# First strip's second-layer input transposed on TensorE, row sums of two strips taken later, bias addition and normalisation swapped, ternary weights loaded in two halves

### Which function is being tuned?

```python
def reference(x, W, b, weight):
    # layer norm without gain or shift, eps 1e-5
    f = einsum('bsd,hd->bsh', layernorm(x), W) + b
    e = einsum('bih,bjh->bij', f, f) + distance_bias   # clip(|i-j|, 0, 10) * 0.01
    x = x + einsum('bij,bjh->bih', softmax(e), f)
    scale = maximum(mean(abs(weight)), 1e-5)
    w_ternary = clip(round(weight / scale), -1, 1)
    return x + einsum('bsi,oi->bso', layernorm(x), w_ternary * scale)
```

### What was edited?

- `ln2_apply` of the strip before now stands ahead of `copy_row` and `sub` on VectorE; `sub` of strip 3 stands after the first half of strip 1's output, and on ScalarE the `rstd` comes before the next load.
- The first strip's `ln2` is transposed by TensorE (`o_pack`, 8 transposes at product 10 of strip 2) and copied out of PSUM by ScalarE (`o_pack_out`) instead of a DMA transpose.
- `lsum` of strips 2 and 3 stands at product 26 instead of 6.
- The ternary weights `wqT` are loaded in two halves of 1 MB: the upper one by the sync queue ahead of `load(1)`, the lower one by GpSimd's queue after all scores are stored.

```diff
--- before.py
+++ after.py
@@ -253,6 +253,7 @@
         d_ft = [sem(f"d_ft{i}") for i in range(2)]
         d_qs = [sem(f"d_qs{i}") for i in range(2)]
         d_wq = sem("d_wq")
+        d_wq0 = sem("d_wq0")
         d_row = [sem(f"d_row{i}") for i in range(3)]
         d_col = [sem(f"d_col{i}") for i in range(3)]
         d_res = [sem(f"d_res{i}") for i in range(2)]
@@ -273,15 +274,15 @@
                 "fold", "ng", "tmp", "sub", "l", "rl", "o1", "l2", "fin",
                 "tot", "scale", "lt", "wq", "mc")]
 
-        a_ln, a_rs, a_te, a_fT, a_er, a_abs, a_row, a_col, a_pk = [
+        a_ln, a_rs, a_te, a_fT, a_er, a_abs, a_row, a_col, a_pk, a_op = [
             sem("a_" + n) for n in (
                 "ln", "rs", "te", "fT", "er", "abs", "row", "col",
-                "pk")]
-
-        p_tr, p_fT, p_er, p_fold, p_mr, p_tot, p_l, p_av, p_ff, p_pk = [
+                "pk", "op")]
+
+        p_tr, p_fT, p_er, p_fold, p_mr, p_tot, p_l, p_av, p_ff, p_pk, p_op = [
             sem("p_" + n) for n in (
                 "tr", "fT", "er", "fold", "mr", "tot", "l", "av", "ff",
-                "pk")]
+                "pk", "op")]
 
 
         def x_slot(s):
@@ -321,6 +322,10 @@
 
         def two_no(t):
             return 16 * (t // 2 + 1)
+
+        def l2_no(t):
+
+            return 16 * (t // 2 + t % 2)
 
         def pt_no(t):
 
@@ -407,8 +412,11 @@
                 eng.wait_ge(a_col, t)
                 if t == 1:
                     for i in newest(N_SC - 1):
-                        if SLOT[i] < 4:
-                            eng.wait_ge(d_er[SLOT[i]], er_no(i))
+                        eng.wait_ge(d_er[SLOT[i]], er_no(i))
+                    for i in range(2):
+                        eng.wait_ge(d_qs[i], two_no(NH - 2 + i))
+                    eng.dma_start(wqT[:, 0:4 * D],
+                                  wq_d[:, 0:4 * D]).then_inc(d_wq0, 16)
                     eng.wait_ge(v_cm, len(CM_NO))
                 else:
                     eng.wait_ge(p_l, t - 1)
@@ -689,8 +697,10 @@
             def ln2_apply(t):
                 n = NST + t
                 eng.wait_ge(a_rs, n + 1)
-                if t >= 1:
-                    eng.wait_ge(d_l2[(t - 1) % 2], two_no(t - 1))
+                if t == 1:
+                    eng.wait_ge(p_op, 1)
+                elif t >= 2:
+                    eng.wait_ge(d_l2[(t - 1) % 2], l2_no(t - 1))
                 eng.tensor_scalar(ln2[:, :], out1[t % 3][:, :],
                                   col(MV + 2 * (n % 2)), col(RSTD + n % 2),
                                   ALU.subtract, ALU.mult).then_inc(v_l2, 1)
@@ -718,13 +728,16 @@
                 ln2_stats(t - 1, 1)
                 if t + 3 < NST:
                     spread_negm(t + 3)
-                if t + 2 < NST:
+                ln2_apply(t - 1)
+                if 2 <= t < LAST - 1:
                     copy_row(t + 2)
                     sub(t + 2)
-                ln2_apply(t - 1)
                 rl(t)
                 out1_half(t, 0)
                 ln2_stats(t, 0)
+                if t == 1:
+                    copy_row(3)
+                    sub(3)
                 if 2 <= t < LAST:
                     final(t - 2, 0)
                     final(t - 2, 1)
@@ -783,6 +796,11 @@
                 eng.copy(pT[1][:, a:a + n],
                          bank[4 + k % 2][:, :].bitcast(BF16)[:, 0:n]).then_inc(
                              a_pk, 1)
+
+            def o_pack_out():
+                eng.wait_ge(p_op, 1)
+                eng.copy(ln2T[0][:, :],
+                         bank[4][:, :].bitcast(BF16)).then_inc(a_op, 1)
 
             def project(u, h):
                 i = PIDX[(u, h)]
@@ -926,10 +944,12 @@
             for t in range(NST):
                 if 2 <= t + 1 < NST:
                     exp_col(t + 1)
+                if t == 2:
+                    o_pack_out()
+                if t >= 1:
+                    rstd(NST + t - 1)
                 if t + 4 < NST:
                     load(eng, t + 4)
-                if t >= 1:
-                    rstd(NST + t - 1)
                 if t + 2 < NST:
                     exp_row(t + 2)
             rstd(NST + LAST)
@@ -1038,6 +1058,16 @@
                     if j == b - 1:
                         inst.then_inc(p_pk, 1)
 
+            def o_pack():
+
+                eng.wait_ge(v_l2, 1)
+                tb = bank[4][:, :].bitcast(BF16)
+                for j in range(NH):
+                    inst = eng.transpose(tb[:, j * P:(j + 1) * P],
+                                         ln2[:, j * P:(j + 1) * P], idb[:, :])
+                    if j == NH - 1:
+                        inst.then_inc(p_op, 1)
+
             def negm_rows(t):
                 eng.wait_ge(v_tmp, t)
                 if t == 1:
@@ -1061,10 +1091,13 @@
                     if nb == 0:
                         if t == LAST:
                             eng.wait_ge(a_te, len(TSEQ))
+                        elif t == 0:
+                            eng.wait_ge(a_op, 1)
                         else:
-                            eng.wait_ge(d_l2[t % 2], two_no(t))
+                            eng.wait_ge(d_l2[t % 2], l2_no(t))
                     if t == 0:
                         eng.wait_ge(d_wq, 16)
+                        eng.wait_ge(d_wq0, 16)
                     else:
                         eng.wait_ge(v_fin, half_no(t - 1, nb))
                     if (t, nb) == (LAST, 1):
@@ -1161,6 +1194,11 @@
                         elif (nb, pos) == (0, 6):
                             if t + 2 < NST:
                                 negm_rows(t + 2)
+                            if t not in (2, 3):
+                                lsum(t)
+                        elif t == 2 and (nb, pos) == (0, 10):
+                            o_pack()
+                        elif t in (2, 3) and (nb, pos) == (0, 26):
                             lsum(t)
                         if t == 0 and (nb, pos) in P_PACK_IN:
                             p_pack(P_PACK_IN[nb, pos])
@@ -1302,6 +1340,10 @@
                         q_store(k)
                         if k + 2 < NH:
                             ft_load(NH + k + 2)
+            for k in range(2):
+                eng.wait_ge(d_qs[k], two_no(NH - 2 + k))
+            eng.wait_ge(p_fT, len(PSEQ))
+            eng.dma_start(wqT[:, 4 * D:], wq_d[:, 4 * D:]).then_inc(d_wq, 16)
             load(eng, 1)
             ptrans(0)
             for t in range(2, 4):
@@ -1309,16 +1351,10 @@
             for t in range(NST):
                 if 2 <= t + 1 < NST:
                     ptrans(t + 1)
-                if t == 1:
-                    for k in range(2):
-                        eng.wait_ge(d_qs[k], two_no(NH - 2 + k))
-                    for i in newest(N_SC - 1):
-                        eng.wait_ge(d_er[SLOT[i]], er_no(i))
-                    eng.dma_start(wqT[:, :], wq_d[:, :]).then_inc(d_wq, 16)
+                if t >= 2:
+                    ln2_trans(t - 1)
                 if 2 <= t + 1 < NST:
                     res_load(t + 1)
-                if t >= 1:
-                    ln2_trans(t - 1)
                 if t >= 2:
                     out_store(t - 2)
             out_store(LAST - 1)
```

### What did one profiled run look like?

How to read it: one execution, slowest core, us unless ns; L and a number is a source line. 1 busy time by engine, 2 the same in 40 slices (tenths; PEclk the granted TensorE clock), 3 DMA queues, 4 the chain that set the end, 5 groups by cost and what they waited for, 6 DMA issues and landing times.

```text
span 952.6 us, 15153 instructions; the slowest of 8 cores (940.0 to 952.6 us)
## 1 busy us (share of the span) xinstructions
PE 924.3 (97%) x4643; PEld 450.8 (47%) x4643; DVE 577.8 (61%) x910; ACT 311.3 (33%) x477; POOL 286.2 (30%) x306
## 2 busy tenths in 40 slices
PE   7999999999999999759999999999999999999998
PEld 6764444444444455324444444444444444444443
DVE  5677687978784775634545535636546556566433
ACT  3645554333433344311232222223133123132110
POOL 5112131223131221530330532533434334334220
PEclk9999999999999999979999999999999999999999
DMA  8589999999777669997889999999989979978332
GB/s 271 200 249 208 263 288 222 281 231 274 170 207 163 179 173 266 293 174 200 217 259 196 186 284 182 200 285 224 241 204 245 230 202 246 243 187 198 101 83 73
DMA packets 254623, 204.79 MB, mean 215 GB/s; under 512 B 162000, under 2 KB 226128, under 8 KB 252496
## 3 DMA queue, kind: packets, MB, share of 16 engines
q1 hardware_dynamic: 183472, 109.44, 52.6%
q10 hardware_dynamic: 60032, 58.72, 22.4%
q0 software_dynamic: 11040, 35.66, 11.4%
HBM read 111.22 MB, written 53.48 MB: 173 GB/s over the span
## 4 chain that ended last, share of the span: by engine, by line
PE 89%; DMA 6%; SPq 2%; DVE 1%; issue 1%; ACT 0%; DVEq 0%; ACTq 0%
PE pb L1172 43%; PE pb L1000 22%; PE pb L983 12%; PE pb L1073 11%; DMA eB<-escr 3%; DMA ln2T<-ln 2%; SPq L361 1%; DMA xb<-x 1%; SPq L1252 1%; PE pb L961 0%; DVE lnb L471 0%; PE pb L1056 0%; DVE ln L694 0%; PE pb L1047 0%; PE pb L1085 0%
## 5 line engine op out<-in xcount | busy, mean ns | idle before, releaser
L1000 PE MATMUL pb<-fT 128*128 128x512 bf16 (+3 forms) x1152 | 231.0, 361 | 0.3 <-ACT fT L800 0.3
L1172 PE MATMUL pb<-f,pTa 128*128 128x512 bf16 x1024 | 231.0, 380 | 0.0
L1172 PE MATMUL pb<-f,pTb 128*128 128x512 bf16 x1024 | 228.4, 379 | 0.0
L671 DVE SCALAR_TENSOR_TENSOR o<-pb,st,xres 128x512 f32<-128x512 f32 x64 | 48.0, 750 | 197.1 <-PE pb L1172 189.1
L1000 PEld LDWEIGHTS pb<-fT 128*128 128x128 bf16 x1152 | 110.2, 98 | 116.9 <-issue 0.5
L1172 PEld LDWEIGHTS pb<-f,pTa 128*128 128x128 bf16 x1024 | 100.6, 99 | 116.5 <-issue 1.8
L1172 PEld LDWEIGHTS pb<-f,pTb 128*128 128x128 bf16 x1024 | 100.2, 99 | 117.2
L393 POOL DMA_DIRECT2D escr<-er x128 | 69.8, 546 | 232.1 <-ACT er L822 158.8
L1073 PE MATMUL pb<-wqT,ln2T 128*128 128x512 bf16 x504 | 115.3, 382 | 9.8 <-DMA ln2T<-ln 9.8
L432 POOL TENSOR_TENSOR acc<-acc 128x128 f32<-128x128 f32 (+6 forms) x90 | 111.0, 1233 | 12.9
L983 PE MATMUL pb<-ln1T,WT 128*128 128x512 bf16 (+1 forms) x640 | 113.7, 337 | 0.5 <-ACT ln1T L775 0.3
(11 more groups left out here) (88 smaller groups left out, 537.1 us busy)
## 6 DMA issues: line engine op xcount, KB each, us to landing
escr<-er POOLq DMA_DIRECT2D x105, 256.0 KB, 6.2
out<-outb SPq DMA_DIRECT2D x31, 512.0 KB, 4.8
xres<-x SPq DMA_DIRECT2D x30, 512.0 KB, 7.3
xb<-x SPq DMA_DIRECT2D x27, 512.0 KB, 5.8
fst<-ft SPq DMA_DIRECT2D x16, 512.0 KB, 6.8
wst<-wt SPq DMA_DIRECT2D x8, 512.0 KB, 12.8
escr<-eB POOLq DMA_DIRECT2D x15, 256.0 KB, 2.3
eB<-escr ACTq DMA_DIRECT2D x2, 1856.0 KB, 26.7
```

The costliest lines, as they stand in the source:

```text
L1000: inst = eng.matmul(bk[:, 0:n].rearrange("p (a x) -> p a x", x=P), fT4[:, I, h, :], fT4[:, 4 * cc:4 * cc + n // P, h, :], start=(h == 0), ...
L1172: inst = eng.matmul(bank[2 * (t % 2) + nb][:, :], pT[t % 2][:, j * P:(j + 1) * P], f_sb[:, j * D + nb * 512:j * D + (nb + 1) * 512], start ...
```

### What were the times without the change?

| | |
|---|---|
| time, median of 3 runs | 951.2 us (946.22 to 951.42) |
| time of the profiled execution | 954.17 us |
| its span, slowest core (core 3) | 952.6 us |
| spans of cores 0 to 7 | 943.4, 940.6, 940.2, 952.6, 949.4, 940.0, 941.5, 944.4 us |
| mean granted TensorE clock, core 3, core 5 | 0.991, 0.996 |
| TensorE (PE) busy | 924.3 us, 97% |
| VectorE (DVE), ScalarE (ACT), GpSimd (POOL) busy | 577.8, 311.3, 286.2 us |
| share of PE in the chain that ended last | 89% |
| granted clock on core 3, 400 to 410, 410 to 420, 420 to 430 us | 0.83, 0.67, 0.82 |

### What happened to the run time?

The kernel now needs 1.1% less time.

The changed kernel took 942.43 us against 951.31 us for the kernel before (medians of six runs each); the ratio is 0.9891, 95% interval 0.985 to 0.9932. It is faster by about 9 us, in the forecast range of 932 to 943, and 5 us above the forecast 937.

A forecast was written before the change was run, and what follows sets the result against it. TensorE, busy about 17.5 us per strip, sets the time nearly everywhere, so only its idle time and the clock that it costs can be won; median 951.2 - 16 + 2 gives 937 us, range 932 to 943.

The forecast's parts named there:

- Two waits, both to be won: Slowest core, third strip: TensorE waits 5.25 us for GpSimd's row sums, then 9.78 us for the first strip's DMA transpose.
- The rows are ready before TensorE transposes them, which costs 0.6 us: Third strip: normalisation, no longer behind the 4 us bias addition, finishes before the transposes' place; these add about 0.6 us on TensorE.
- The start of the second layer, about 405 us and then 3.45 us of products: Slowest core: second layer starts near 405 instead of 420.7 us and runs 1.6 us shorter at full clock; 17.3 us won.
- From the slowest core to the median: The median 951.2 us execution's slowest core must be about 1.5 us shorter than the profiled one's; 16 us are subtracted.
- No price for the weights in halves: Ternary weights, half on GpSimd's queue: delays to later steps appear only in the 955 us case, not in the 937 sum.
- its slower case: GpSimd's weight half and earlier-needed loads delay bias addition, row exponentials and DMA transposes, each waiting near 10 us: 955 us; chance 0.03.
- The clock: Slowest core's 16 second-layer products, 5.04 us after the wait where later ones take 3.45, run 1.6 us shorter at full clock.
- The other cores have less to give: A core of 940.0 us, with no transpose wait and 4.1 us for the sums, comes out near 935 to 936.
- A late transpose of the second strip's rows, 2 us allowed: Second strip's rows, still by DMA, have some 16 us; a 19.8 us transpose would cost 4 us; 2 us allowed.

### Why was the prediction right, and where it fell short?

**The main cause.** Before, VectorE normalised the first strip's rows only behind the bias addition of strip 3, which itself waited for a load. On the slowest core of the kernel before:

```profile
393.92 4.16 DVE L560 TENSOR_TENSOR eB<-eB,mrow 128x3840 f32<-128x3840 f32 x1 [5.99 <-DMA eB<-escr]
397.99 2.56 DVE L694 TENSOR_SCALAR ln<-o,st 128x1024 bf16<-128x1024 f32 x1
```

The rows left at 400.6 us, landed 19.8 us later, and TensorE stood for 9.8 us. On seven of the eight cores that wait was shorter or absent (4.5 us on one, 0.5 on another, none on five); what all eight had was the wait for GpSimd's row sums, 3.7 to 5.3 us, and it hid how late the rows were. Taking the normalisation first (with the reciprocal root that it needs ahead of a load on ScalarE), together with the later row sums, was enough for the whole gain: that kernel, with none of the rest of the change, took 940.67 us against 955.03 (ratio 0.9838, 0.9783 to 0.9893), where the full change has 0.9891 (0.985 to 0.9932). The later row sums alone gave nothing (955.36 against 955.03 us, ratio 0.9999), since then all eight cores waited for the rows, 2.0 to 17.5 us. With the rest in place they are worth about 3 us: the changed kernel with the sums back at product 6 took 945.3 us against 942.4 (a ratio of 0.994 to the kernel before, against 0.9891; the intervals overlap), and TensorE's time from the row sums of strip 1 to the first second-layer product was 26.3 us there against 23.0, medians of the cores. The new order without the later row sums was run only with the rest of the change, not by itself.

**Two waits, both to be won: right.** The prediction had a wait of 5.25 us for GpSimd's sums and one of 9.78 us for the transposed rows. Both are gone, though a shorter wait came in the place of the second; the sums are waited for 0.7 us at most, and 0.8 were forecast. It summed them for the slowest core along TensorE's own order, and that is how they count: the first gives nothing while the second stands behind it.

**The rows are ready before TensorE transposes them, which costs 0.6 us: right.** On the slowest core of the changed kernel the normalisation ended at 394.8 us and the transposes ran at 400.46, 0.61 us long. The normalisation took 3.61 us there, from 391.14 on, and 0.81 for a later strip while GpSimd was idle; GpSimd's addition ran from 390.39 to 394.2. The Trainium skill, page "SBUF — State Buffer", section "Who interferes with whom", says that VectorE in its two-port modes and GpSimd share a pair of ports under an exclusive lock. This trace agrees: the instruction ended 0.55 us after GpSimd's was over.

**The start of the second layer, about 405 us and then 3.45 us of products: this step failed.** Of the 5.4 us between forecast and result most lies here. On the slowest core of the changed kernel the products began at 409.10 us, after 3.15 us of waiting, and took 6.53 us, which is 2.9 us more than the 3.61 us of a core at full clock. The prediction counted the normalisation, the transposes and the products, and left out that ScalarE's copy of the transposed rows stands behind the column exponentials of strip 3. That chain goes load, bias addition, exponentials, copy, and only then products. With the copy ahead of the exponentials no core waited, all products took 3.62 us and the time was 938.26 us, 1.3 above the forecast.

**From the slowest core to the median: this term was 1.5 us off.** The forecast took 17.3 us from the slowest core of the profiled execution and then 16 from the median, with the slowest core of the median execution some 1.5 us shorter. The times make that 3.0 us (954.17 less 951.2; the span of 952.6 is 1.6 us below its time of 954.17, and it is the same 1.6 after the change, 941.4 and 942.99). With 3.0 the same sum is 951.2 - 14.3 + 2, or 938.9 us. So that the time fell into the range of 932 to 943, by 0.6 us, is partly luck: 6 us of the slowest core were missing from the sum, and the range and the 2 us set aside for another wait, which did not come, made room for them.

**No price for the weights in halves: a missed term.** The prediction let the two halves make later steps late only in its slower case. They did a little of that: the load of strip 3's columns took 27.4 to 30.6 us where it took 17.7 to 26.5 before. The half that GpSimd's queue sends left 8 to 12 us behind this load and was under way beside it. With the weights in one piece again the load took 20.3 to 26.3, the wait for the copy was 0.3 us at most, and the time 939.27 us. The larger case, every load and transpose late in turn and 955 us, did not come: between strip 3 and the last strip TensorE waits for nothing on any core, and at the end for 0.9 us as before.

**The clock.** The prediction gave back 1.6 us of slow products. On four cores the wait of 2.5 to 3.5 us was followed by 16 products of 5.2 to 6.5 us, on the other four (0.5 to 2.7 us) by 3.61 us. On the slowest core the granted clock was 1.00 up to 405 us, 0.82 in the next 5 us and 0.50, its lower level of 1.2 GHz, from 410 to 415. The Trainium skill, page "TensorE: Matmul & The Clock Gate", section "What's actually happening", has the slow level as the default that activity lifts. The rows agree: the products were slow after the idle time, and full speed came back while TensorE worked.

**The other cores have less to give: right.** The core without a wait for the transpose went from 940.0 to 934.7 us, where 935 to 936 was forecast, and the one at 952.6 to 937.7, where it was 935.3. **A late transpose of the second strip's rows, 2 us allowed: did not come.** Those transposes took 5.6 to 8.0 us and none was waited for.

### What carries over to other kernels?

When two waits of one engine follow each other, removing the first gives only what the second leaves; follow the engine's own order to the next stop before adding up. When a product moves from a DMA to an engine, the copy out of PSUM takes a place in another engine's program order: look at what stands ahead of it there and what that waits for. A transfer moved earlier is not free; find the load that is under way beside it, and who waits for that.

### What the hardware did that was not expected

The DMA transpose of the first strip's 128x1024 bf16 rows took from 9.6 to 21.3 us to land on the eight cores of one execution (with the later row sums alone), and the longest of them sets the time. Before, six of the eight had taken 9.3 to 10.6 us and two 15.9 and 19.8; sent about 6 us earlier, in the kernel with the new order, they took 11.6 to 18.3 us, so a part of what the earlier issue wins was lost again in longer transfers. And the clock did not follow the length of a wait alone: in that kernel a wait of 2.0 us was followed by 16 products of 5.30 us, and one of 3.4 us, on another core, by 3.61 us.
